# Attention's output projection inside the attention block, the first pair's stacks loaded in the experts' block, and two smaller changes

### Which function is being tuned?

```python
def _L1_attn_ref(x, Wqkv, bqkv, Wout, bout):
    n_heads = 16
    ...
    scores = jnp.einsum('bqhd,bkhd->bhqk', q, k) / math.sqrt(head_dim)
    scores = scores + slopes[None, :, None, None] * bias[None, None]
    probs = jax.nn.softmax(scores, axis=-1)
    out = jnp.einsum('bhqk,bkhd->bqhd', probs, v).reshape(B, L, D)
    return out @ Wout + bout
def _L1_ffn_ref(input_emb, w_router, wi, wo):
    ...
    router_logits = jnp.einsum('gth,he->gte', x.astype(jnp.float32), w_router.astype(jnp.float32))
    gate, idx = jax.lax.top_k(router_probs, K)
    ...
    h = jax.nn.relu(jnp.einsum('egch,ehf->egcf', expert_in, wi))
    expert_out = jnp.einsum('egcf,efh->egch', h, wo)
    y = jnp.einsum('gtec,egch->gth', combine, expert_out)
...
xn = _layernorm(x, axis=-1)
x = x + _L1_attn_ref(xn, ...) + _L1_ffn_ref(xn, ...)
```

### What does the change do?

The router's weights stand as eight columns beside the value weights, and one matmul of 264 columns gives both; the first two tiles are normalised before VectorE waits for the tables and scales the q weights. In the experts' block the second matmul waits for each part of the hidden layer by itself, and SyncE issues the loads of attention's first pair and its tables there. The fourth block is gone: in attention's block the sums of batches 0 to 2 are inverted in pair 25, the inverses loaded in pairs 26 to 28 into buffers of their own or the experts' old weight buffers, the rows in pairs 28 to 30 into freed stacks. Seven output tiles stand between the scores of the last pair, the rest behind it; batch 3 is done in two parts, 14 heads and 2 heads. ScalarE's queue stores the output two tiles at a time.

```diff
-        wr = m.sb("w_router1", [P, HC, E])
+        wvr = m.sb("w_v_router", [P, HC, D + E])
...
-        ps_lg = [ps[:, 2 + s, 0:E] for s in range(2)]
-        ps_v = [ps[:, 4 + s, 0:D] for s in range(2)]
+        ps_vr = [ps[:, 4 + s, 0:D + E] for s in range(2)]
...
+            for s in range(XN):
+                sp.sem_inc(xn_stored[s], 16)
+            sp.dma_start(wvr[:, :, 0:D], v_out["w"]).then_inc(wr_loaded, 16)
+            sp.dma_start(wvr[:, :, D:D + E], wr_src).then_inc(wr_loaded, 16)
...
-            pe.wait_ge(wr_loaded, 16)
-            pe.wait_ge(wv_loaded, 16 * len(v_out["loads"]))
+            pe.wait_ge(wr_loaded, 32)
...
-                    nc.tensor.matmul(ps_v[s], xt[s][:, c, :], v_out["w"][:, c, :], start=(c == 0), stop=(c == HC - 1))
-                for c in range(HC):
-                    last = nc.tensor.matmul(ps_lg[s], xt[s][:, c, :], wr[:, c, :], start=(c == 0), stop=(c == HC - 1))
+                    last = nc.tensor.matmul(ps_vr[s], xt[s][:, c, :], wvr[:, c, :], start=(c == 0), stop=(c == HC - 1))
...
+            normalise(0, 0, 0)
+            normalise(1, 1, 0)
+            dve.wait_ge(wv_loaded, 16 * len(v_out["loads"]))
             dve.wait_ge(loaded, 16 * 4)
             V.tensor_tensor(wqk[:, :, 0:D], wqk[:, :, 0:D], spread(q_unit_row[:], 1, [P, HC, D]), ALU.mult).then_inc(scaled, 1)
             V.tensor_scalar(bqk[:, 0:HC], bqk[:, 0:HC], q_unit[:, 0:1], None, ALU.mult).then_inc(scaled, 1)
             dve.sem_inc(low_ready, BANKS)
-            pipelined(dve, NT, normalise, keep_logits, ahead=2, unroll=XN)
+            for i in range(NT):
+                if i + 2 < NT:
+                    normalise(i + 2, (i + 2) % XN, (i + 2) // XN)
+                keep_logits(i, i % XN, i // XN)
...
+    def ahead(sp):
+        sp.dma_start(tri_q[:].rearrange("p a q -> p (a q)"), w["tri_by_query"]).then_inc(tables_loaded, 16)
+        rows(sp, q, tables_loaded)
+        load(sp, 0, q, k, tri_k, stack_loaded)
...
+        inv = [spare[0][:], spare[1][:].rearrange("p (c a) d -> p c (a d)", c=HC)]
+        inv += [m.sb(f"o_inverse_rows{b}", [P, HC, SEQ])[:] for b in (2, 3)]
+        o_rows = [ks[b][:] for b in range(EARLY)]
...
+            def load_rows(b):
+                sp.dma_start(o_rows[b], o_dram[b * D:(b + 1) * D, :].rearrange("(c p) t -> p c t", p=P)).then_inc(o_loaded[b], 16)
+
+            def load_inverse(b):
+                for c in range(HC):
+                    h0 = b * HEADS + c * HPT
+                    src = r_dram[h0:h0 + HPT, :].unsqueeze(1).to_broadcast([HPT, HD, SEQ])
+                    sp.dma_start(inv[b][:, c, :], src).then_inc(inv_loaded[b], 16)
...
+            def load_late_inverse(n):
+                sp.wait_ge(inverse_ready, n + 2)
+                sp.dma_start(r_dram[late_heads(n), :].rearrange("h (a t) -> (h a) t", t=P), late[n][1][:]).then_inc(inverse_stored, 16)
+                sp.wait_ge(inverse_stored, 16 * n + 32)
+                for c, a, b in late_parts(n):
+                    h0 = EARLY * HEADS + c * HPT
+                    src = r_dram[h0 + a // HD:h0 + b // HD, :].unsqueeze(1).to_broadcast([(b - a) // HD, HD, SEQ])
+                    sp.dma_start(inv[EARLY][a:b, c, :], src).then_inc(late_loaded[n], 16)
+
+            with sp.Fori(0, EARLY * 2) as j:
+                for s in range(RING):
+                    body(j * RING + s, s)
+            for s in range(RING):
+                p = EARLY * 8 + s
+                maxima(p + 1, (s + 1) % RING)
+                if s == 0:
+                    for n in range(2):
+                        sp.wait_ge(o_stored[n], STORES * (1 + EARLY * 4))
+                    sp.dma_start(sums[:], s_dram[0:EARLY * HEADS, :].rearrange("h (a t) -> (h a) t", t=512)).then_inc(sums_loaded, 16)
+                    sp.dma_start(wo[:], w_out).then_inc(wo_loaded, 16)
+                if s == 1:
+                    sp.wait_ge(inverse_ready, 1)
+                    sp.dma_start(r_dram[0:EARLY * HEADS, :].rearrange("h (a t) -> (h a) t", t=512), inverse[:]).then_inc(inverse_stored, 16)
+                if s == 2:
+                    sp.wait_ge(inverse_stored, 16)
+                    load_inverse(0)
+                if s == 3:
+                    load_inverse(1)
+                sp.wait_ge(pv_done, p * QT + QT + 2)
+                load(p + RING, s)
+                store(p, s)
+            for s in range(RING - 1):
+                p = PAIRS - RING + s
+                maxima(p + 1, s + 1)
+                if s == 0:
+                    load_inverse(2)
+                sp.wait_ge(pv_done, p * QT + QT + 2)
+                load_rows(s)
+                store(p, s)
+            for n in range(2):
+                sp.wait_ge(o_stored[n], STORES * (1 + PAIRS // 2 - n))
+            load_late_sums(0)
+            load_late_rows(0)
+            load_late_inverse(0)
+            store(PAIRS - 1, RING - 1)
+            sp.wait_ge(o_stored[1], STORES * (1 + PAIRS // 2))
+            load_late_sums(1)
+            load_late_rows(1)
+            load_late_inverse(1)
...
+            def out_tile(t):
+                if t == 0:
+                    pe.wait_ge(wo_loaded, 16)
+                    pe.wait_ge(s1_read, PAIRS * UNITS + 2)
+                if t % QT == 0:
+                    pe.wait_ge(o_ready, t // QT + 1 + t // (EARLY * QT))
+                if t % 2 == 0 and t >= 8:
+                    pe.wait_ge(y_read, t // 2 - 3)
+                for c in range(HC):
+                    last = T.matmul(ps[:, t // 2 % 4, t % 2 * D:t % 2 * D + D], inv[t // QT][:, c, t % QT * P:(t % QT + 1) * P], wo[:, c, :],
+                                    start=(c == 0), stop=(c == HC - 1))
+                last.then_inc(y_done, 1)
...
+                        if p == PAIRS - 1:
+                            out_tile(kb - 1)
...
+            for t in range(BESIDE, NT):
+                out_tile(t)
...
+            for u in range(OUT_UNITS):
+                act.wait_ge(y_read, u + 1)
+                act.dma_start(out[:, 2 * u:2 * u + 2, :], X[:, 2 * u:2 * u + 2, :]).then_inc(out_stored, 16)
+            act.wait_ge(out_stored, OUT_UNITS * 16)
...
+            for p in range(EARLY * 8, PAIRS):
+                s = p % RING
+                body(p, s, min(RING - 1, PAIRS - 1 - p))
+                if p == EARLY * 8 + 1:
+                    dve.wait_ge(sums_loaded, 16)
+                    V.reciprocal(inverse[:], sums[:]).then_inc(inverse_ready, 1)
+                if p == PAIRS - 2:
+                    divide(0)
+                if p == PAIRS - 1:
+                    divide(1)
+                    dve.wait_ge(sums_loaded, 32)
+                    V.reciprocal(late[0][1][:], late[0][0][:]).then_inc(inverse_ready, 1)
+                    add_out(0)
+                    divide(2)
+                    add_out(1)
+                    divide_late(0, ((0, 0, P), (1, 0, P - 2 * HD)))
+                keep_o(p, s)
+            add_out(2)
+            add_out(3)
+            dve.wait_ge(sums_loaded, 48)
+            V.reciprocal(late[1][1][:], late[1][0][:]).then_inc(inverse_ready, 1)
+            for u in range(4, EARLY * 4 - 2):
+                add_out(u)
...
-                pe.wait_ge(h_low, e * FC + FC + 4)
                 for c, (first, _) in enumerate(CH):
                     for f in range(FC):
+                        if c == 0:
+                            pe.wait_ge(h_low, e * FC + f + 1 + 4)
...
+            start["load"](sp, 1)
+            attention_first["ahead"](sp)
+            store(0, 0, 0)
+            start["load"](sp, 2)
+            store(1, 1, 0)
+            with sp.Fori(1, E // 2 - 1) as j:
```

More of the change, by code:

```diff
@@ L1353, with slope_of, head_rows, attention_start @@
 EXP_BASE = 4
-def attention(nc, signals, X, v, q_dram, k_dram, bias_dram, o_dram, s_dram, route, y_dram, w, const):
+STACK_LOADS = 16 * 13
+FIRST_TABLES = 16 * 3
+def slope_of(p):
+    return p % SLOPES
+def head_rows(h, first=0, count=STACK):
+    return slice(h * ROW_TILE + first, h * ROW_TILE + first + count)
+def attention_start(nc, signals, m, q_dram, k_dram, bias_dram, w):
+    q = m.sb("q_stack0", [P, SEQ])
+    k = m.sb("k_stack0", [P, 2, SEQ])
+    tri_k = m.sb("tri_by_key0", [P, 2, P], BF16)
+    tri_q = m.sb("tri_by_query", [P, 2, P], BF16)
+    stack_loaded, tables_loaded = signals.sem("first_stack_loaded"), signals.sem("first_attn_tables_loaded")
+    def rows(sp, q, loaded):
+        for h in range(2):
+            sp.dma_start(q[head_rows(h, PART_ROWS, BIAS_ROWS), :], bias_dram[SLOPES * K_ROWS:, :]).then_inc(loaded, 16)
+    def load(sp, p, q, k, tri_k, loaded):
+        both_sides = lambda ap: ap.rearrange("o d t -> (o d) t").unsqueeze(1).to_broadcast([HD, 2, SEQ])
+        for h in range(2):
+            bh = bass.ds(p * 2 + h, 1)
+            sp.dma_start(q[head_rows(h, 0, 2 * HD), :], q_dram[0, bh].to_broadcast([2, HD, SEQ])).then_inc(loaded, 16)
```

(113 more changed lines are left out.)

62 lines of the change are left out of this document (44 added, 18 removed).

### Where does the old version spend its time?

How to read it: one execution, slowest core, us unless ns; L and a number is a source line. 1 busy time by engine, 2 the same in 40 slices (tenths; PEclk the granted TensorE clock), 3 DMA queues, 4 the chain that set the end, 5 groups by cost and what they waited for, 6 DMA issues and landing times. The chain is left out here.

```text
span 1902.3 us, 36034 instructions
## 1 busy us (share of the span) xinstructions
PE 1673.2 (88%) x11470; PEld 1028.2 (54%) x11473; DVE 1157.7 (61%) x1727; ACT 850.9 (45%) x1613; POOL 318.9 (17%) x512
## 2 busy tenths in 40 slices
PE   5997999999996995995996589999999999999846
PEld 5564666666665885844895334444444444444315
DVE  5761222222223775585552679999999999999714
ACT  3411222222223331433442067777777777777730
POOL 0002222222213441005321001111111111111100
PEclk9998999999998997997998599999999999999978
DMA  5711111111112122365533344444444444444026
GB/s 174 253 42 39 45 44 44 47 44 47 44 39 86 52 61 81 121 258 175 161 124 90 68 73 76 75 75 75 78 83 82 80 81 79 78 77 76 19 71 216
DMA packets 108936, 168.04 MB, mean 88 GB/s; under 512 B 22852, under 2 KB 69956, under 8 KB 108460
## 3 DMA queue, kind: packets, MB, share of 16 engines
q1 hardware_dynamic: 95212, 136.71, 27.7%
q0 software_dynamic: 10560, 28.85, 6.5%
q10 hardware_dynamic: 3072, 1.16, 0.2%
HBM read 119.59 MB, written 46.55 MB: 87 GB/s over the span
## 5 line engine op out<-in xcount | busy, mean ns | idle before, releaser
L1627 ACT ACTIVATE prob<-ps_attn 128x512 f32<-128x512 f32 x1024 | 555.9, 595 | 252.3 <-PE ps_attn L1571 183.5
L1653 DVE TENSOR_REDUCE top<-ps_attn 128x2 f32<-128x1024 f32 x512 | 601.2, 1219 | 90.6 <-PE ps_attn L1547 62.4
L1564 PE MATMUL ps_attn<-q_stack,k_stack 54*128 54x512 f32 (+3 forms) x1408 | 260.5, 411 | 41.6 <-ACT prob L1627 13.9
L1564 PEld LDWEIGHTS ps_attn<-q_stack,k_stack 54*128 54x128 f32 x1408 | 118.7, 185 | 310.2 <-ACT prob L1627 267.3
L1584 PE MATMUL ps_attn<-prob,v_stage 128*32 128x512 f32 x2048 | 274.4, 608 | 0.2 <-ACT prob L1627 0.2
L1540 PE MATMUL ps_attn<-k_stack,q_stack 52*128 52x512 f32 (+3 forms) x1408 | 217.6, 386 | 44.4 <-DMA tri_by_key<-in_tri_by_key 33.5
L966 DVE TENSOR_TENSOR hidden<-silu,ps_routed 128x512 f32<-128x512 f32 x72 | 49.5, 687 | 217.3 <-PE ps_routed L894 217.3
L1540 PEld LDWEIGHTS ps_attn<-k_stack,q_stack 52*128 52x128 f32 x1408 | 129.9, 194 | 67.8 <-DMA tri_by_key<-in_tri_by_key 34.0
L894 PE MATMUL ps_routed<-wg,rows_t 128*128 x288 | 137.5, 600 | 1.0 <-issue 0.5
L903 PE MATMUL ps_routed<-wd,hidden_t 128*128 x576 | 136.2, 379 | 1.0 <-DVE hidden_t L971 1.0
L894 PE MATMUL ps_routed<-wu,rows_t 128*128 x288 | 136.1, 595 | 0.0
(11 more groups left out here) (280 smaller groups left out, 2485.3 us busy)
## 6 DMA issues: line engine op xcount, KB each, us to landing
k_stack<-k_dram SPq DMA_DIRECT2D x192, 128.0 KB
y_rows_dram<-y_rows SPq DMA_DIRECT2D x72, 128.0 KB, 1.7
xn_rows_dram<-xn_stage SPq DMA_DIRECT2D x64, 128.0 KB, 1.7
wi_raw<-in_wi SPq DMA_DIRECT2D x8, 1024.0 KB, 5.2
wo_raw<-in_wo SPq DMA_DIRECT2D x8, 1024.0 KB, 7.6
q_dram<-qk_part SPq DMA_DIRECT2D x16, 512.0 KB, 2.8
k_dram<-qk_part SPq DMA_DIRECT2D x16, 512.0 KB, 3.8
q_stack<-q_dram SPq DMA_DIRECT2D x64, 128.0 KB
```

What stands on the lines that cost most here:

```text
L1564: last = T.matmul(ps[:, banks[h], a - half * 512:b - half * 512], ks[s][tile, side, kb * P:(kb + 1) * P].bitcast(F22), qs[s][tile, a:b].bi ...
L1627: nc.scalar.activation(prob[kb % 2][:, c, :], ps[:, SCORE_BANKS[u % 3], :], ACT.Exp, scale=UNIT[c % 2]).then_inc(exp_ready, 1)
L1653: V.reduce_max(top[:, half, :, qb], ps[:, 2 * half:2 * half + 2, :], AX.X).then_inc(s1_read, 1)
```

### How fast was the old version?

| | |
|---|---|
| time, median of 3 runs (lowest to highest) | 1913.99 us (1908.38 to 1915.33) |
| profiled execution, its time and span | 1904.14 us, 1902.3 us |
| mean granted TensorE clock, share of full | 0.955 |
| busy: TensorE matmuls | 1673.2 us (88%) |
| busy: VectorE | 1157.7 us (61%) |
| busy: ScalarE | 850.9 us (45%) |
| VectorE, one row maximum of attention | 1219 ns, x512 |
| VectorE idle ahead of the router stage's statistics, until a table has landed | 6.58 us, to 746.88 |
| TensorE from 760 to 800 us, the router's tiles | busy 39.71 us |
| DMA share from 980 to 1020 us (experts), from 1780 to 1800 us (attention) | 0.39 and 0.37, 0.12 |
| TensorE from 1820 to 1830, from 1830 to 1840 us | busy 7.74 us, 0.04 us |
| TensorE waiting in the last stage for divided rows | 33.2 us in 6 waits |

### What was expected?

It took four serial stretches, where the whole core waits or TensorE alone is busy, to bound the gain: savings sum to 91 us, less 4 us of cost, so 1914 less 87 is 1827 us, range 1810 to 1852.

### What happened to the run time?

Change in run time: -4.2%.

The changed kernel takes 1830.26 us (median of 4 runs, 1825.5 to 1832.45) where the kernel before takes 1911.18 (4 runs, 1907.05 to 1915.33): 0.9582 of its time, 95% interval 0.9556 to 0.9608, about 81 us less. The profiled execution spans 1827.3 us at a mean granted TensorE clock of 0.964, beside 1902.3 us at 0.955.

A forecast was written before the change was run, and what follows sets the result against it.

The forecast's parts named there:

- The two large savings: Last stage and start of attention, where TensorE waits for transfers: 44 us and 28 us to be saved.
- the router's head start: Router: VectorE waits 6.58 us for tables before its statistics; doing the first rows ahead of scaling weights saves 6 us.
- the cost of 4 us: Last pairs of attention: large loads queue ahead of the maxima's transfers, seven tiles go between the scores; 4 us lost.
- The tail: Last stage, 72 us from last scores to end: three batches' inverses and loads move under the last eight pairs; saves 44.
- the links of the chain left behind the last pair: Behind the last pair: copy, store, sums, reciprocal, store, inverse load, multiplication, eight tiles, addition and store; 26 to 28 us.
- the load of 32 inverse rows: One link of the chain behind the last pair, put at 3 us.
- The eight last tiles: Token tiles left behind the last pair, put at 8 us.
- The start of attention: TensorE's 28.9 us wait for the first stack goes, as it is loaded under the experts; saves 28 us.
- The router: Router's 32 tiles, 48 us with TensorE full: 9 us from its matmuls and 6 from VectorE's earlier first rows.
- About 9: Router: its separate matmuls, 16.3 busy us, go and the widened ones give little back; about 9 us saved.
- The experts: Experts' second matmul waits for the last low part, 5.4 us in all; 4 us saved.
- The slower side: SyncE's single queue, blocked by waits, holds back stacks and maxima some 12 us a pair; kernel ends at 1930; chance 0.02.

### Why was the prediction right, and where its terms were off?

Forecast were 1827 us, 87 less; measured are 1830.26, 81 less, and 75 less between the two profiled executions, on which the terms below are measured. The two large savings came about as described. One step failed, the router's head start, and other terms were mis-sized: the cost of 4 us was 10.2, and the savings of the tail, attention's start and the router came out 2 to 4 us short each. That the median lies only 3 us off is in part luck: it fell by 6 us more than the profiled executions did, as the one before took 1904.14 us where the median of its kernel is 1911.18.

**The main cause of the gain is work that no longer stands where the whole core waits.** Call tail what follows the beginning of the last multiplication by values. Dividing and projecting attention's output made it 72.8 us long, and it takes 30.6 now. With the same tiles and stores in the same block, but all of it issued behind the last pair of heads, that tail took 89.2 us and the kernel 1877.4; with the small stores ahead of the large loads 83.0 us and 1871.4. So in this form neither the missing block boundary nor the finer stores gave anything that shows; the gain is that most of the 8 MB of rows and inverses move under the last eight pairs. (Those two kernels loaded 1024 tokens at a time and the old block 512, so a small gain of the boundary or the stores is not excluded.)

**The tail, 44 us forecast, 42.2 measured.** I had listed the links of the chain left behind the last pair; they add up to 25.6 us and were put at 26 to 28. One was mis-sized: the load of 32 inverse rows takes 7.03 us and not 3. I had scaled down a load of twice the size (256 KB in 6.94 us), but neither time is that of a load alone: beside the 256 KB some 1.2 MB of other loads moved, beside the 128 KB about 1.5 MB of output stores from ScalarE's queue. In the kernel with everything behind the last pair the same 128 KB load had the DMA engines to itself and took 5.15 us, with its packets at 7.8% of the engines' time; so some 2 us of the 7.03 may be the stores', and 3 was too little even without them. The wrong size costs less than it seems: while that load runs, TensorE projects the earlier tokens, and it waits only 2.3 us for it. The eight last tiles take 8.9 us (8 forecast), as the granted clock is at half from 1816 to 1818 us, after this wait; the eight before took 7.1.

**The start of attention, 28 us forecast, 24.2 measured.** TensorE idles 5.0 us between the experts and the first score, where it idled 29.2. The 28.9 us wait for the first pair's stacks went, but 4.8 us of VectorE's entry into the block showed behind it. With these loads alone put back into attention's block the wait is 30.2 us and the kernel takes 1857.1 us, 27 more: the term stands by itself.

**The router, 15 us forecast, 12.5 measured: near in the sum by luck, wrong in its parts.** The forecast took 9 us for the router's matmuls that join the wide ones, and 6 for starting the first tiles ahead of the tables. "About 9" was too little, and its rows don't lead to it: 16.3 of 64.1 busy us in a loop of 50.6 us (forecast with 48) is 12.9. At full clock a tile took 1.48 us with the router's matmuls apart and takes 1.12 without, and 32 times the difference is 11.5 us. With them put apart again the kernel took 1848.6 us, 18 more, and the loop 57.8 us and not 44.9. TensorE's weight loads were busy 9.33 of 10 us there and are 7.62 of 10 now, so a matmul of 8 columns seems to cost its weights and not its columns. The Trainium skill ("TensorE: Matmul & The Clock Gate", section "LDWEIGHTS (loading the stationary operand)") gives P / 1.2 ns for a weight load of P columns, whatever the rows; four loads of 128 columns to a tile are then 0.43 us, an estimate by that page. The 0.36 us measured is near it. The 6 us for the earlier first tiles did not come. This is the step that failed. The changed kernel's timeline of TensorE shows why (start us, us, engine, line, what, count [idle before]):

```profile
743.93 1.09 PE L1123 MATMUL ps_route<-ident,xn_stage 128*128 128x128 f32 x4 [13.11 <-DVE xn_stage L1225]
745.21 2.12 PE L1131 MATMUL ps_route<-w_v_router,xt_stage 128*128 128x264 f32 x4 [0.18 <-ACT xt_stage L1178]
751.74 0.69 PE L1123 MATMUL ps_route<-ident,xn_stage 128*128 128x128 f32 x2 [4.41 <-DVE xn_stage L1225]
```

TensorE starts at 743.9 us and not at 751.0, does one tile, and then waits 4.4 us for the third tile's rows, since VectorE makes them behind the loads and the scaling of the q weights as before:

```profile
750.54 0.69 DVE L1239 TENSOR_TENSOR w_qk<-w_qk,q_unit_row 128x512 f32<-128x512 f32 x1 [6.46 <-DMA q_unit<-in_q_unit]
```

And the granted clock, which had risen to full by 755 us before the change, is at 0.72 from 755 to 759 us. Of the 12.5 us the matmuls' 11.5 and some 1.5 of VectorE's straight-line code (before, every fourth tile took 0.2 us more, at its loop's turn) leave about nothing for the head start; no run takes it alone. With the router's matmuls apart and the head start kept, the q/k projection began at 804.2 us, later than the 802.5 of the kernel before.

**The experts, 4 us forecast, 5.7 measured.** The kernel before had 5.4 us of TensorE's waits for the hidden layer's low part; the changed kernel's list has none. No run takes this part of the change alone.

**The cost in attention, 4 us forecast, 10.2 measured.** Two things were named, large loads ahead of the maxima's transfers and the seven output tiles; a third was missed, VectorE's reciprocal. Of the pairs, numbered 0 to 31, those from 25 to 28 take 5.5 us more than before and the last 7.2; 2.5 us less elsewhere make 10.2. Pair 25 takes 3.3 us longer, and the timeline there reads:

```profile
1651.28 3.34 DVE L1858 RECIPROCAL o_inverse<-o_sums 96x512 f32<-96x512 f32 x1
...
1654.54 0.62 DVE L1840 COPY o_stage<-ps_attn 128x512 f32<-128x512 f32 x1
...
1655.31 1.94 PE L1699 MATMUL ps_attn<-prob,v_stage 128*32 128x512 f32 x8 [2.56 <-DVE o_stage L1840]
```

VectorE is nearly full in attention (20.8 of 22.9 us), so its reciprocal of 3.3 us goes into the pair's length; the copy behind it holds up TensorE for 2.6 us. The clock pays too (length, busy us of PE, PEld, DVE, ACT, POOL, granted clock, DMA share, GB/s):

```profile
1650.00:1655.00 5.00, 2.62 (x28) 1.22 (x25) 5.00 (x4) 3.25 (x6) 2.50 (x6) 0.99 0.05 10
1655.00:1660.00 5.00, 4.69 (x32) 2.33 (x36) 3.68 (x5) 1.15 (x3) 0.21 (x1) 0.50 0.75 158
1660.00:1665.00 5.00, 4.85 (x40) 1.54 (x36) 3.42 (x3) 3.19 (x6) 0.00 (x0) 0.83 0.85 172
1665.00:1670.00 5.00, 4.85 (x54) 2.17 (x50) 4.79 (x9) 4.00 (x8) 0.00 (x0) 1.00 0.14 52
```

Full speed until TensorE paused at 1652.8, half of it from 1655 to 1660, that is 1.2 and not 2.4 GHz, and full again from 1665 us. With the reciprocal left out pair 25 took 22.9 us again, and pairs 25 to 28 together 94.6; with neither the reciprocal nor the loads they took 91.0. The changed kernel's take 97.2, and 98.7 to 100.1 in three other traces with the same code there. So these pairs' cost is 6 to 9 us, part VectorE's (2.5 to 5.5) and part the transfers' (3.6). The whole kernel took 1829.2 us without the reciprocal, which noise does not tell from 1830.3. The seven tiles hold TensorE's last multiplication back by 7.1 us, but taking them away gained nothing: with the tiles behind the pair the kernel took 1832.6 us, because VectorE's last copy then waited for the inverses of batch 3's first 14 heads.

**The slower side.** The way to a slower time that I had named was SyncE's queue, blocked by waits, at some 12 us a pair. The most that one of pairs 25 to 28 lost is 3.3 us in the changed kernel, and 5.2 in a trace of the same code. The last pair took 7.2 us longer (27.6 and not 20.4).

### What carries over to other kernels?

Work that stands alone behind a long loop is worth most of its length when it can go under the loop's last turns, and what it costs there is a fraction (here 52 to 59 us of tail for about 11 us in the pairs); joining blocks without moving the work made this kernel's tail no shorter. Cost a narrow matmul by the length that it adds to a tile at full clock: columns beside a wide matmul are nearly free here (36.9 busy us beside 34.1 for 32 tiles), a matmul of their own took 0.36 us a tile. A head start for one engine is worth only what its successor in the chain can use; look for what the next tile waits for, and for the clock after the gap. Before you scale the time of a transfer, look at what else moved beside it. And before you read a pair's length in one trace, look at the same pair in another run of the same code: here they differed by up to 5 us.

### What did the hardware show that I had not expected?

- The issue of a load on SyncE's queue, 0.4 to 0.7 us elsewhere, held the engine for 5 to 11 us when about eight large loads were outstanding, and a store of 56 KB issued behind them landed 22.8 us later (1.9 us when nothing large was ahead).
- A load that spreads 2 rows of inverses over 32 partitions (128 KB) took 7.03 us beside some 1.5 MB of output stores and 5.15 us with no other traffic. Even then its packets took only 7.8% of the 16 DMA engines' time, so the volume does not set its length; the cause is open.
- One pause of 2.6 us in TensorE's work, in a stretch where it was 90% busy, was followed by about 7 us with the granted clock at half (0.50 from 1655 to 1660 us, 0.83 from 1660 to 1665). Another of 2.3 us, from 1812.9 us on, was followed by some 3 us at half.
